# A blocked Mamba scan: states carried across blocks of 128 tokens in place of score blocks off the diagonal

**Profile.** One profiled execution on the slowest core, in us unless ns is written; L12 is line 12 of the kernel. 1 busy time (PEld: TensorE's weight loads), 2 busy tenths in 40 slices (PEclk: granted clock), 3 DMA queues, 4 the chain that ended last, 5 costly groups with the idle time before them and its releaser, 6 DMA issues. The chain is left out here.

```text
span 1755.8 us, 30481 instructions
## 1 busy us (share of the span) xinstructions
PE 1556.9 (89%) x9424; PEld 1242.1 (71%) x9425; DVE 1175.9 (67%) x2642; ACT 631.6 (36%) x1243; POOL 538.6 (31%) x594
## 2 busy tenths in 40 slices
PE   6798989899999999898989898989898976887776
PEld 5677677778677777777777777777777765666665
DVE  6776777676767776767676867777677664455444
ACT  4343434343424343433434343434343421122221
POOL 0304041313222131314140505040403135356555
PEclk9899999999999999999999999999999996988888
DMA  3101101020202020202020201111110106377775
GB/s 127 48 1 43 56 34 64 29 70 13 85 11 88 1 97 1 98 1 97 1 98 1 80 18 64 35 43 54 40 58 31 43 25 198 108 231 232 234 227 166
DMA packets 97329, 129.36 MB, mean 74 GB/s; under 512 B 12780, under 2 KB 83951, under 8 KB 97072
## 3 DMA queue, kind: packets, MB, share of 16 engines
q1 hardware_dynamic: 77520, 74.84, 14.1%
q0 software_dynamic: 19680, 52.79, 8.3%
HBM read 74.82 MB, written 53.81 MB: 73 GB/s over the span
## 5 line engine op out<-in xcount | busy, mean ns | idle before, releaser
L496 PE MATMUL yout<-gm,xct 128*128 128x512 f32 (+3 forms) x1024 | 286.8, 436 | 0.7 <-issue 0.7
L496 PEld LDWEIGHTS yout<-gm,xct 128*128 128x128 f32 x1024 | 179.8, 191 | 106.7 <-issue 63.2
L781 DVE SCALAR_TENSOR_TENSOR xc<-proj,convs,xc 128x511 f32<-128x511 f32 (+2 forms) x192 | 143.7, 749 | 89.2 <-ACT xc L629 84.7
L469 PEld LDWEIGHTS level<-cb 64*128 64x128 f32 x1792 | 115.5, 196 | 113.6 <-DVE gm L813 60.5
L469 PE MATMUL level<-cb 64*128 64x64 f32 x1792 | 130.8, 287 | 72.8 <-DVE gm L813 64.0
L1096 POOL TENSOR_SCALAR var_eps<-mv 128x8 f32<-128x8 f32 x16 | 3.9, 242 | 596.7 <-DVE mv L755 596.7
L512 PE MATMUL yout<-wout_hi,gy_hi 128*128 128x256 f32 x512 | 149.6, 292 | 33.6 <-DVE xc L825 15.2
L825 DVE SCALAR_TENSOR_TENSOR xc<-xc,convs,yout 128x512 f32<-128x512 f32 x128 | 95.5, 746 | 119.8 <-PE yout L496 117.0
L1176 POOL DMA_INDIRECT out_x<-xc,pos x136 | 135.9, 999 | 98.8 <-DVE pos L1082 57.0
L1121 POOL DMA_INDIRECT xs_dram<-xn,pos x128 | 127.4, 996 | 124.1 <-DVE pos L916 89.9
L781 DVE SCALAR_TENSOR_TENSOR xc<-yout,convs,xc 128x511 f32<-128x511 f32 (+2 forms) x192 | 143.0, 745 | 23.0 <-ACT xc L629 18.5
(11 more groups left out here) (168 smaller groups left out, 3300.7 us busy)
## 6 DMA issues: line engine op xcount, KB each, us to landing
xn<-xs_dram SPq DMA_DIRECT2D x136, 128.5 KB, 3.1
xc<-rs_dram SPq DMA_DIRECT2D x136, 128.0 KB, 3.1
xn<-in_x SPq DMA_DIRECT2D x16, 1024.0 KB, 8.1
res<-in_x SPq DMA_DIRECT2D x16, 1024.0 KB, 5.7
out_x<-xc,pos POOLq DMA_INDIRECT x136, 3.2
xs_dram<-xn,pos POOLq DMA_INDIRECT x128, 2.5
rs_dram<-res,pos POOLq DMA_INDIRECT x128, 2.4
xc<-in_ew SPq DMA_DIRECT2D x1, 2048.0 KB, 17.8
```

Source lines behind the costliest of these rows:

```text
L469: ins = pe.matmul(level_bank[ab][:, j * P:j * P + P // 2], left, right, start=True, stop=True)
L496: ins = pe.matmul(ps[:, j * P:L], xct[:, j, c * P:(c + 1) * P], gm[:, ab, j * L:(j + 1) * L - j * P], start=(j == 0), stop=(j == KB - 1))
L781: ins = dve.scalar_tensor_tensor(out_c[:, s:L], unit_bank[u % 4][:, 0:L - s], convs[:, c, DC - 1 - s:DC - s], out_c[:, s:L], ALU.mult, ALU ...
```

**Starting point.**

| | before |
|---|---|
| time, median of 3 runs | 1758.49 us (1758.42 to 1759.01) |
| the profiled execution, its own time | 1758.01 us |
| its span | 1755.8 us |
| TensorE matmul busy | 1556.9 us, 89% |
| VectorE busy | 1175.9 us, 67% |
| ScalarE busy | 631.6 us, 36% |
| GpSimd busy | 538.6 us, 31% |

**Computes.**

```python
xn = layernorm(x)
xz = einsum('bld,ed->ble', xn, W_in); x_in, z = split(xz, 2)       # 512 + 512 channels
xc = silu(depthwise_conv4(x_in) + conv_b)
ssm = xc @ W_x.T; Bm, Cm, dt = ssm[:64], ssm[64:128], softplus(ssm[-1])   # last axis
A = -exp(A_log)                                                     # 64 states
def step(h, (x_t, B_t, C_t, dt_t)):
    h = exp(A * dt_t) * h + x_t[:, None] * (B_t * dt_t)[None, :]    # 512 x 64
    return h, h @ C_t
y = scan(step) ; y = (y + xc * D) * silu(z) ; mamba = y @ W_out.T
moe = expert_w[argmax(softmax(xn @ gate_w + gate_b))] applied to xn, plus its bias
out = x + mamba + moe
```

**Modification.**

- The six score blocks above the diagonal are no longer made. `turn_keys` turns three blocks of decayed B, `block_state` forms for blocks 0, 1 and 2 the state (64 x 512 for each sequence, both sequences in one bank) from turned B and turned x, ScalarE copies it to `hst`, and `carry_states` adds the state of the block before, decayed, on VectorE.
- `products_y` makes four banks of y at a time: four products of 128 columns on the diagonal for each bank, and then, for the blocks 1 to 3, a product of the carried state (64 rows) with decayed C, added in the same bank.
- `xct` holds both sequences; the turns of the second stand between the units of the projection.
- The order of gating is by channel group, with both sequences in turn; all of it stands ahead of the softplus of pair m on VectorE.
- The diagonal of `gm` is written by ScalarE at the end of the step before, not by VectorE at the start; the decay and mask of a level stand one unit earlier in VectorE's program.
- The gate's high and low weights lie in one operand (columns 0 to 7 and 32 to 39), so that the logits take two products for each half of the features in place of three; their sum is made as they are turned.
- ScalarE loads the tables of exp and silu by a small activation of its own ahead of their use.

The diff, cut to its core:

```diff
-C_TRA, C_XA, C_XB, C_TRB = 10, 14, 16, 18
+C_TRA, C_TRB, C_BK, C_ST = 10, 14, 18, 19
...
-CROSS_AT = {13: (0,), 14: (1,), 15: (2, 3)}
+TURN_AT = {1: 0, 3: 1, 5: 2, 7: 3}
+STATES = KB - 1
+STATE_AT = 12
...
-        kx = sb("kx", [P, 2 * P])
-        xct = sb("xct", [P, KB, DI])
-        gm = sb("gm", [P, 2, KB * L])
+        bkt = sb("bkt", [P, STATES * P])
+        hst = sb("hst", [P, STATES, DI])
+        xct = sb("xct", [P, 2, KB, DI])
+        gm = sb("gm", [P, 2, L])
+        weights_in = sb("weights_in", [P, KD * (2 * DI + E) + CD * DM + P + LEVELS * P // 2])
...
-                    for wi, xi in ((gate_hi, xt_hi), (gate_hi, xt_lo), (gate_lo, xt_hi)):
-                        ins = pe.matmul(ps[:, :], wi[:, k, :], xi[:, k, ab, :], start=(n == 0), stop=(n == 3 * KD - 1))
+                    for xi in (xt_hi, xt_lo):
+                        ins = pe.matmul(ps[:, :], gate_two[:, k, :], xi[:, k, ab, :], start=(n == 0), stop=(n == 2 * KD - 1))
...
-            def cross(n, part):
...
-                    pe.matmul(ps[:, 0:2 * P], suf[:, P:2 * P], kx[s, :], start=True, stop=True)
-                    pe.matmul(ps[:, 2 * P:3 * P], suf[:, 2 * P:3 * P], pre[:, 3 * P:4 * P], start=True,
-                              stop=True).then_inc(stage_full, 1)
-                else:
-                    pe.matmul(ps[:, 0:P], suf[:, 0:P], pre[:, P:2 * P], start=True, stop=True)
-                    pe.matmul(ps[:, P:3 * P], pre[:, 0:P], kx[s, :], start=True, stop=True).then_inc(stage_full, 1)
-
-            def product_y(n, ab, c, with_ab=False):
-                if with_ab and ab == 0 and c < 2:
-                    unit_done(n.plus(1), 4 * CD - 4 + c)
-                if c == 0:
-                    after(pe, level_done, n.count(LEV, LEVELS))
-                    after(pe, stage_copied, n.count(STAGE, (C_TRB if ab else C_XB)  + (KB if ab else 0)))
-                ps = yout.begin(n, YOUT, ab * CD + c)
-                for j in range(KB):
-                    ins = pe.matmul(ps[:, j * P:L], xct[:, j, c * P:(c + 1) * P],
-                                    gm[:, ab, j * L:(j + 1) * L - j * P], start=(j == 0), stop=(j == KB - 1))
-                ins.then_inc(yout_full, 1)
+            def turn_keys(n):
+
+                after(pe, kq_ready, n.count(KQ, KQ))
+                ps = stage.begin(n, STAGE, C_BK)
+                for j in range(STATES):
+                    ins = pe.transpose(ps[:, j * P:(j + 1) * P], cb[:, 1, j * P:(j + 1) * P], ident[:, :])
+                ins.then_inc(stage_full, 1)
+
+            def block_state(n, j):
+
+                if j == 0:
+                    after(pe, stage_copied, n.count(STAGE, C_BK + 1))
+                ps = stage.begin(n, STAGE, C_ST + j)
+                for ab in range(2):
+                    ins = pe.matmul(ps[ab * DS:(ab + 1) * DS, :], bkt[:, j * P + ab * DS:j * P + (ab + 1) * DS],
+                                    xct[:, ab, j, :], start=True, stop=True)
+                ins.then_inc(stage_full, 1)
+
+            def products_y(n, half, with_ab):
+
+                after(pe, level_done, n.count(LEV, LEVELS))
+                after(pe, stage_copied, n.count(STAGE, C_TRB + KB))
+                four = [(c, ab) for c in (2 * half, 2 * half + 1) for ab in range(2)]
+                for v, (c, ab) in enumerate(four):
+                    if half:
+                        after(pe, yout_done, n.count(YOUT, v + 1))
+                    else:
+                        after(pe, yout_done, n.count(YOUT, 0))
+                        if with_ab:
+                            unit_done(n.plus(1), 4 * CD - 4 + v)
+                    for j in range(KB):
+                        pe.matmul(unit_bank[v][:, j * P:(j + 1) * P], xct[:, ab, j, c * P:(c + 1) * P],
+                                  gm[:, ab, j * P:(j + 1) * P], start=(j == 0), stop=False, skip_group_check=True)
+                after(pe, h_ready, n.count(2, 2))
+                for v in (0, 2):
+                    for j in range(1, KB):
+                        for ab in range(2):
+                            c, s = four[v][0], slice(ab * DS, (ab + 1) * DS)
+                            ins = pe.matmul(unit_bank[v + ab][:, j * P:(j + 1) * P], hst[s, j - 1, c * P:(c + 1) * P],
+                                            cb[s, 0, j * P:(j + 1) * P], start=False, stop=(j == KB - 1),
+                                            skip_group_check=True)
+                            if j == KB - 1:
+                                ins.then_inc(yout_full, 1)
 
             def product_out(n, o):
 
                 ab, half = o // 2, o % 2
+                if o == 0:
+                    pe.wait_ge(wout_split, 2)
                 if half == 0:
-                    pe.wait_ge(wout_split, 2)
-                    after(pe, gated, n.count(2 * CD, (ab + 1) * CD))
-                ps = yout.begin(n, YOUT, 2 * CD + o)
+                    after(pe, gated, n.count(2 * CD, 2 * CD - 1 + ab))
+                after(pe, yout_done, n.count(YOUT, 2 * CD + max(0, o - 1)))
+                ps = yout_bank[o % 2]
...
-                    if do_cd and u in CROSS_AT:
-                        for part in CROSS_AT[u]:
-                            cross(n, part)
-                if do_cd:
-                    for c in range(CD):
-                        product_y(n, 0, c, do_ab)
-                if do_cd:
-                    for j in range(KB):
-                        turn_xc(n, 1, j)
+                    if do_cd and u in TURN_AT:
+                        turn_xc(n, 1, TURN_AT[u])
+                    if do_cd and u == STATE_AT:
+                        turn_keys(n)
+                    if do_cd and u > STATE_AT:
+                        block_state(n, u - STATE_AT - 1)
+                if do_cd:
+                    products_y(n, 0, do_ab)
                 if do_ab:
                     logits(m, 0), logits(m, 1)
                 if do_cd:
-                    product_y(n, 1, 0), product_y(n, 1, 1)
+                    products_y(n, 1, do_ab)
                 if do_ab:
                     for g in range(3):
                         token_products(m, g)
-                if do_cd:
-                    product_y(n, 1, 2), product_y(n, 1, 3)
...
+            def xct_copy(n, ab, j):
+                k = (C_TRB if ab else C_TRA) + j
+                staged(n, k, xct[:, ab, j, :], bank(n, k)[:, :])
+
+            def state_copy(n, j):
+                staged(n, C_ST + j, hst[:, j, :], bank(n, C_ST + j)[:, :])
+
+            def switch_table(fn):
+
+                act.activation(primed[:, 1:2], primed[:, 0:1], fn)
+
+            def clear_gm(m):
+
+                act.wait_ge(wout_split, 2)
+                act.wait_ge(large_ready, 1)
+                after(act, diag_ready, m.count(1, 1))
+                after(act, yout_full, m.plus(-1).count(YOUT, 2 * CD))
+                for ab in range(2):
+                    for j in range(KB):
+                        ins = act.activation(gm[:, ab, j * P:(j + 1) * P], ident[:, :], ACT.Copy,
+                                             scale=diag[:, 2 * j + ab:2 * j + ab + 1])
+                ins.then_inc(gm_cleared, 1)
...
+                for u in range(16):
                     if do_ab:
-                        units(m, us)
-                if do_cd:
-                    cross_copy(n, 2)
+                        units(m, [u])
+                    if do_cd and u in TURN_AT:
+                        xct_copy(n, 1, TURN_AT[u])
+                    if do_cd and u == STATE_AT:
+                        staged(n, C_BK, bkt[:, :], bank(n, C_BK)[:, 0:STATES * P])
+                    if do_cd and u > STATE_AT:
+                        state_copy(n, u - STATE_AT - 1)
...
+                    switch_table(ACT.Exp)
...
+                if do_cd:
+                    for v in range(4):
+                        gated_high(n, v)
+                for g in range(3):
+                    if do_ab:
                         nq = min(3, QB - 3 * g)
                         after(act, stage_full, m.count(STAGE, B_BC + g + 1))
                         ps = bank(m, B_BC + g)[:, 0:nq * w].rearrange("p (q n) -> p q n", n=w)
                         for t in range(2):
                             act.activation(bc[:, t, 3 * g:3 * g + nq, :], ps[:, :, t * DS:(t + 1) * DS], ACT.Copy)
                         act.activation(raw_dt[:, 3 * g:3 * g + nq], ps[:, :, 2 * DS], ACT.Copy).then_inc(stage_copied, 1)
+                    if do_cd:
+                        gated_high(n, 4 + g)
+                if do_cd:
+                    gated_high(n, 7)
+                if do_ab:
                     after(act, softplus_step, m.count(SOFTPLUS, 1))
                     act.activation(sp[1][:, :], sp[0][:, :], ACT.Exp).then_inc(exp_ready, 1)
...
+                    after(act, yout_full, m.plus(-1).count(YOUT, 2 * CD))
...
+                    switch_table(ACT.Silu)
                     staged(m, B_RANK, rk[:, :], bank(m, B_RANK)[:, 0:2 * E])
-
...
```

(127 more changed lines are left out.)

51 lines of the change are left out of this document (19 added, 32 removed).

**Forecast.** TensorE was taken to bound the steps over the pairs, by work and idle time: 2.1 + 1.0 + 3.5 - 1 = 5.6 us per step, 90 us over 16 steps, 1758 - 90 = 1668 us, range 1630 to 1718.

**Outcome.** Faster: a run takes 11.0% less time than it did.

| | before | after |
|---|---|---|
| time, median | 1758.75 us (1758.42 to 1765.19, 4 runs) | 1566.59 us (1563.14 to 1569.20, 4 runs) |
| span of the profiled execution | 1755.8 us | 1567.4 us |
| TensorE matmul busy | 1556.9 us, 89% | 1429.4 us, 91% |
| VectorE busy | 1175.9 us, 67% | 1154.0 us, 74% |
| ScalarE busy | 631.6 us, 36% | 675.0 us, 43% |

The change made the kernel faster: the ratio is 0.890 with a 95% interval of 0.887 to 0.893.

A forecast was written before the change was run, and what follows sets the result against it.

The forecast's parts named there:

- The step that priced the new products of 64 rows and of 64 weight columns like full ones: TensorE's steps over the pairs: 20.2 us of work out, 18.1 in, so 2.1 us saved per step.
- The step that set the idle time's fall to 2.5 us per step, net: TensorE's idle time per step: 3.5 us of waits go, about 1 us of new waiting comes.
- Waits of the score products for VectorE's masked copy: TensorE's scores wait 4.0 us per step; 2.5 go with the diagonal on ScalarE and masks a unit earlier.
- Waits for the copies of turned x: TensorE's waits for copies of turned x, now hidden in the projection: another 1 us per step goes.
- New waits behind softplus: Softplus stands behind all gating, so turns of B and dt may wait about 1 us per step.
- The logits: On TensorE they lose 4 of 12 products that took 2.9 us together: 1.0 us saved per step.
- The products on the diagonal: 32 short products on TensorE for y, priced like the token products at 0.23 us each.
- The strongest way to the other side: VectorE's gating starts after carried states, softplus and routing later; TensorE waits 5 us more per step: 1788 us; slower given 0.06.

**Why the prediction was wrong.**

The prediction had the right direction, the right engine and a gain of 5.6 us per step, 90 us in all; 12.7 us per step and 192 us in all were measured. Two of its steps failed. The first is worth 4.6 us of the 7.1 us per step that were missing, the second 2.0 us.

**The step that priced the new products of 64 rows and of 64 weight columns like full ones failed.** It took 0.23 us for each of the 24 products of carried state with C, and 5.2 us for the six state products. They cost 0.128 us and 3.0 us. The main cause of the gain is here: y and all that feeds it take 13.8 us of TensorE per step (5.3 and 5.2 for y, 3.0 for the states, 0.25 for the turned B) where they took 20.6 (17.4 for y and 3.2 for the score blocks above the diagonal). That is 6.8 us saved, against 2.1 forecast (56 products at the 7.31 / 32 us that it read would be 12.8 and not 12.5 us, so its own price gives 1.8). Of the difference of 4.7 us the two sizes are 4.6. They are small because the two sequences lie on the two halves of the array, as input rows for the carried states and as weight columns for the state products, and products on different halves run at the same time: in the trace their records start in pairs 0.007 us apart. With the state products made to lie on the same columns the pair took 1.95 us in place of 1.01 and the kernel 1613.3 us; with the carried-state products ordered by sequence, three of one and three of the other, the twelve took 1.86 us in place of 1.54 and the kernel 1582.3 us; with both, 1621.3 us, which is 55 us lost, although 18 of 24 records of the carried-state products still ran in pairs. No run made all of them run one by one. The rows of the kernel before did not show the price: its blocks above the diagonal keep to one half at a time and pay for every column, and its score products, which alternate the halves, have only 64 columns and cost 0.13 us each (1.04 us for eight), which looks like a price by columns. The product of 128 columns in alternation costs the same 0.13 us. The hint lay one level deeper: the single records of those score products, too, start in pairs 0.007 us apart. The prediction priced by columns alone. The section "The mechanism" in "TensorE: Matmul & The Clock Gate" of the Trainium skill says that products in different row groups overlap, with starts about 4 ns apart. By that, two of 128 columns on opposite halves should cost little more than one, and the trace agrees: starts 0.007 us apart, and 0.22 us from pair to pair, as much as for one alone (0.26 us for a pair with the entry and exit of the twelve shared out).

**The step that set the idle time's fall to 2.5 us per step, net, failed.** It fell by 4.5 us.
- Waits of the score products for VectorE's masked copy: 2.5 us forecast, 2.9 us gone (43.2 us over 15 steps to none). The prediction had 4.0 us per step as there to lose, 64.0 us over 16 steps; 20.8 us of them lie outside the 15 steps.
- Waits of the product with W_out for VectorE's gating and residual: 33.5 us over 15 steps, 2.2 us per step. The prediction put them at nothing. They went with the new order, in which gating is no longer broken up by softplus and routing; this is read from the two traces and was not isolated by a run.
- Waits for the copies of turned x: 1 us forecast, hardly any gone (10.9 to 6.8 us over 15 steps, 0.3 per step).
- New waits behind softplus: 1 us forecast, 0.9 us measured (9.9 us for the copy of raw dt, 3.0 us for B times dt, over 15 steps).

**What the runs add on the waits.** With VectorE's schedule of the scores put back whole (the diagonal written by VectorE at the start of the step, and every mask later in its program), the kernel took 1635.1 us, 69 us more. With only the masks of levels 1 to 6 put back one unit later, the profiled span grew by 20.9 us; with them one unit earlier in the kernel before, its span fell by 17.0 us. The rest of the 69 us came with the late start, where VectorE wrote the diagonal and the first mask. Half of the 69 us is not waiting: after a wait of 2 us TensorE's granted clock was 0.73 in the next 6.4 us, with the engine busy throughout, and 130 us of the steps ran at 1.2 GHz against 59 us. That half is not what the change gained, as the steps of the kernel before ran only 48 us at 1.2 GHz, with the same waits of 2 us. From before to after the clock gave nothing back; 11 us more at half speed cost an estimated 0.4 us per step.

**The steps that held.** The logits saved 0.9 us per step, with 1.0 forecast (12 products in 2.90 us to 8 in 1.97). The products on the diagonal cost 0.236 us each, with 0.23 forecast. The strongest way to the other side did not come about: VectorE's gating does start only after the carried states are in, but TensorE has the logits, the second four banks and the token products to do meanwhile, and the product with W_out no longer waits.

**The sum.** 6.8 us for y and the states, 0.9 for the logits, 4.5 of idle time, and about 0.8 for the turns of the second sequence (four at 0.35 us between the units, where they took 2.2 us without their waits; the prediction put this at nothing) make 13.0 us per step, and 12.6 with the 0.4 us for the clock, against 12.7 measured. The terms of TensorE's work are read from one step of each kernel, so that they meet within 0.1 us is in part luck.

**What to carry to other kernels.**

Before a product that fills half of the array is priced, ask what stands next to it: in these traces two products on opposite halves of the rows or of the weight columns cost about as much as one, so two sequences with 64 states each belong on the two halves. One of each in turn was the better order; three and three lost 0.32 us of 1.54, as the second half only started later. A wait of TensorE costs more than its length where the granted clock falls behind it, which it did in some steps and not in others, so the busy time of the same matmuls is to be compared as well as the waits. For a kernel bound by one engine, each wait that this engine has in a step is to be held against the new program order, also those far from the change.

**What the runs showed of the hardware.**

- Fp32 products of 64 rows and 128 columns, alternating the halves of the rows: starts 0.007 us apart, 0.22 us from pair to pair, 0.257 us with entry and exit of twelve shared out. One alone on its half also takes 0.22 us.
- Products of one half did not wait for products of the other that stand ahead of them in the program: ordered three and three, a product seventh in the program started at 672.60 us, ahead of the last records of the first six (672.70 and 672.82), and 18 of 24 records ran in pairs.
- Score products of 64 rows and 64 columns, alternating too, start 0.007 us apart and take 0.22 us from pair to pair, no less than those of 128 columns.
- Two fp32 products of 64 weight columns and 512 columns of x on opposite halves of the weight columns: 1.01 us for the pair. A single one took 1.00 us, and one with all 128 weight columns 0.95 us.
- The same matmuls, 8691 and 8692 of them, were busy for 1151.1 us with few waits and 1186.0 us with a wait of 2 us in each step; the mean granted clock was 0.97 and 0.95, with 59 and 130 us at 1.2 GHz. The kernel before had a wait of 2 us in each step too, and 48 us at 1.2 GHz.
